# Attention inside an eight-core layer: four of nine P tiles transposed by DMA, and masks by a branch

**Profile.** How to read it: one execution, slowest core, us unless ns; L and a number is a source line. 1 busy time by engine, 2 the same in 40 slices (tenths; PEclk the granted TensorE clock), 3 DMA queues, 4 the chain that set the end, 5 groups by cost and what they waited for, 6 DMA issues and landing times.

```text
span 1137.3 us, 21070 instructions; the slowest of 8 cores (1121.3 to 1137.3 us)
## 1 busy us (share of the span) xinstructions
PE 1062.7 (93%) x7084; PEld 568.1 (50%) x7084; DVE 736.0 (65%) x1286; ACT 469.4 (41%) x753; POOL 199.7 (18%) x212
## 2 busy tenths in 40 slices
PE   1898999999999979799999799999999999999998
PEld 1454444444444434344444577777767644444443
DVE  2782444678888757378882788888888656663111
ACT  2683333333333323121111799898898711110000
POOL 0011000000000000000000455656566500000000
PEclk9998999999999989999999999999999999999999
DMA  9888678845766897815101800504235260005221
GB/s 191 278 288 175 136 185 193 170 92 148 213 160 192 199 215 195 188 37 112 37 30 37 289 10 26 113 15 113 39 94 94 40 222 1 1 1 213 77 81 74
DMA packets 39880, 141.46 MB, mean 124 GB/s; under 512 B 4960, under 2 KB 9056, under 8 KB 35552
## 3 DMA queue, kind: packets, MB, share of 16 engines
q1 hardware_dynamic: 29792, 104.46, 28.7%
q0 software_dynamic: 9984, 35.66, 19.2%
HBM read 147.44 MB, written 26.21 MB: 153 GB/s over the span
## 4 chain that ended last, share of the span: by engine, by line
PE 77%; DMA 9%; issue 6%; ACT 4%; DVE 3%; POOL 0%; ACTq 0%; DVEq 0%; SPq 0%; POOLq 0%
PE ps L413 26%; PE ps L404 16%; PE ps L591 10%; PE ps L506 10%; PE ps L526 4%; DMA RW<-wqkv 4%; PE ps L540 3%; PE ps L485 3%; DMA RC<-rrT 2%; PE ps L488 2%; DVE RW L845 2%; DMA vhbm<-stg 2%; ACT RC L694 1%; PE ps L435 1%; ACT RW L688 1%
## 5 line engine op out<-in xcount | busy, mean ns | idle before, releaser
L413 PE MATMUL ps<-RA,RW 128*128 128x512 bf16 x1536 | 337.3, 383 | 10.1 <-ACT sq L657 7.0
L413 PEld LDWEIGHTS ps<-RA,RW 128*128 128x128 bf16 x1536 | 151.2, 99 | 195.7 <-issue 17.9
L404 PE MATMUL ps<-RW,RA 128*128 128x512 bf16 x1024 | 227.7, 383 | 0.0
L845 DVE TENSOR_SCALAR_CACHE_REDUCE RW<-ps 128x1152 f32<-128x1152 f32 x128 | 172.7, 1349 | 28.6 <-PE ps L494 24.9
L404 PEld LDWEIGHTS ps<-RW,RA 128*128 128x128 bf16 x1024 | 100.5, 99 | 120.0 <-issue 4.7
L374 POOL TENSOR_SCALAR RW<-RW,rinv 128x1152 bf16<-128x1152 bf16 x86 | 105.2, 1223 | 184.7 <-DVE rinv L859 184.1
L506 PE MATMUL ps<-RB,RC 128*128 128x512 bf16 x512 | 112.3, 379 | 0.0
L688 ACT ACTIVATE RW<-RW,negm 128x1152 bf16<-128x1152 f32 x86 | 108.5, 1261 | 0.0
L787 DVE TENSOR_TENSOR ps<-ps,sq 128x512 f32<-128x512 f32 x90 | 62.6, 696 | 65.7 <-ACT sq L657 65.6
L654 ACT ACTIVATE RB<-ps,qkw_s 128x512 bf16<-128x512 f32 x64 | 44.0, 687 | 124.0 <-PE ps L413 117.1
L355 POOL DMA_DIRECT2D RW<-wqkv x48 | 25.9, 556 | 390.0 <-PE ps L413 322.1
(11 more groups left out here) (90 smaller groups left out, 1226.7 us busy)
## 6 DMA issues: line engine op xcount, KB each, us to landing
RW<-wqkv POOLq DMA_DIRECT2D x48, 512.0 KB, 14.5
RB<-x_all SPq DMA_DIRECT2D x16, 1024.0 KB, 7.3
RB<-wfT SPq DMA_DIRECT2D x24, 512.0 KB, 5.0
RB<-rrT SPq DMA_DIRECT2D x24, 512.0 KB, 6.8
ffhbm<-stg SPq DMA_DIRECT2D x16, 512.0 KB, 8.1
RA<-x_all SPq DMA_DIRECT2D x8, 1024.0 KB, 9.1
RB<-wo POOLq DMA_DIRECT2D x16, 512.0 KB, 5.2
y<-sq SPq DMA_DIRECT2D x32, 256.0 KB, 2.5
```

What stands on the lines that cost most here:

```text
L404: m = e.matmul(bank(g % 3), xlnT(d, 128 * t, 128), wslot(b)[:, 512 * d:512 * (d + 1)], start=(d == 0), stop=(d == 15))
L413: m = e.matmul(bank(g % 3), wslot(b)[:, 512 * d + 128 * hh:512 * d + 128 * (hh + 1)], xlnT(d, tok, 512), start=(d == 0), stop=(d == 15))
L845: e.tensor_scalar(out=sm(i), in0=scores(i), scalar1=-1.0, scalar2=None, op0=ALU.mult, op1=ALU.min, accum_out=negm[:, i % 4:i % 4 + 1]).the ...
```

**Timings so far.**

| what | value |
|---|---|
| profiled execution's own time | 1138.88 us |
| its span, slowest core (core 5) | 1137.3 us |
| span of core 0; the other seven | 1121.3 us; 1130.2 to 1137.3 us |
| TensorE busy | 1062.7 us (93%) |
| VectorE busy | 736.0 us (65%) |
| ScalarE busy | 469.4 us (41%) |
| GpSimd busy | 199.7 us (18%) |
| reduction of the scores (VectorE, L845) | 128 x 1349 ns |
| exponential (ScalarE, L688) | 1261 ns each |
| copy of four transposed tiles (ScalarE, L681) | 128 x 587 ns |
| copy of five transposed tiles (VectorE, L852) | 128 x 491 ns |
| scaling of the rows (GpSimd, L374) | 1223 ns each |

**Task.**

```python
x = x + attn(layernorm(x))       # hidden 2048, 16 heads of 128, rmsnorm and rope on q and k
    # mask = (q_idx >= k_idx) & (q_idx - k_idx <= 1023); softmax(q k^T / sqrt(128)) v, then @ Wo
x = x + ffn(layernorm(x))        # ternary-quantized input times (ternary weight + variation)^T
```

**Change tried.** SyncE transposes tiles 5 to 8 of P by one transposing transfer of 128 x 512 bf16 a step; TensorE transposes tiles 0 to 4. The copy of those five is done by VectorE in even steps and by ScalarE in odd ones. P and its transpose have six buffers each instead of three and two, the product with V follows six steps behind instead of four, and its output has two banks. The loads that SyncE issued during attention are issued by ScalarE at fixed steps. TensorE reads a flag once and takes one of two copies of the stage: with a halo it adds only the mask of the first and of the last tile; without one (core 0) it writes the mask in place of the scores of halo tiles.

```diff
+PVLAG = 6
+V_BACK_AT = {8: 0, 24: 1, 56: 2}
+X_BACK_AT = {62: 4, 66: 5, 72: 0, 80: 1, 104: 2, 112: 3}
...
+    prob_at = [RW[:, 2176 + 1152 * i:2176 + 1152 * (i + 1)] for i in range(6)]
+    pT_at = ([RW[:, 13952 + 1152 * i:13952 + 1152 * (i + 1)] for i in range(2)]
+             + [stg[:, 1152 * i:1152 * (i + 1)] for i in range(3)] + [sqb[:, 0:1152]])
...
+    def evac_by_act(n):
+        return n % 2 == 1
...
# SyncE
+            for n in range(NSTEP):
+                e.wait_ge(p_out, n + 1)
+                if n >= 6:
+                    e.wait_ge(pv_mm, n - 5)
+                e.dma_start_transpose(out=pT(n)[:, 640:1152].rearrange("p (l q) -> p l q", q=128),
+                                      in_=prob(n)[:, 640:1152]).then_inc(p_T[n % 6], 16)
+            e.wait_ge(pv_mm, NSTEP)
...
# TensorE
+            def s_part(n, base, k0, k1, halo):
+                p, j = divmod(n, NQ)
+                cut = min(max(NQ - j, k0), k1) if not halo else k0
+                masked = [(0, mask_first)] if k0 == 0 and cut == 0 else []
+                if k1 == 9:
+                    masked.append((8, mask_last))
+                if cut > k0:
+                    m = e.matmul(ps[:, base + 128 * k0:base + 128 * cut], ident[:], mask_all[:, 0:128 * (cut - k0)],
+                                 start=True, stop=cut == k1)
+                if cut < k1:
+                    m = e.matmul(ps[:, base + 128 * cut:base + 128 * k1], q_ap(n), kT(HEADS[p], 128 * (j + cut), 128 * (k1 - cut)),
+                                 start=cut == k0, stop=not masked)
+                for i, (u, mask) in enumerate(masked):
+                    m = e.matmul(ps[:, base + 128 * u:base + 128 * (u + 1)], ident[:], mask, start=False, stop=i == len(masked) - 1)
+                return m
...
+            def s_last(n, halo):
+                if n % 2 == 0:
+                    s_part(n, 0, 8, 9, halo).then_inc(s_mm, 1)
+                else:
+                    s_part(n, 1408, 0, 1, halo).then_inc(s_mm, 1)
...
+                    n = i - PVLAG
+                    if 0 <= n:
...
+                        e.wait_ge(p_T[n % 6], 16 * (n // 6 + 1))
...
+                        if n % 4 == 0 and n >= 8:
+                            e.wait_ge(o_out, n // 4 - 1)
+                        o = 3072 + 512 * (n // 4 % 2) + 128 * (n % 4)
...
+                        for l in range(5):
+                            m = e.transpose(psb[:, 5120 + 128 * l:5248 + 128 * l], prob(n)[:, 128 * l:128 * (l + 1)], ident[:])
+                        m.then_inc(t_pe, 1)
...
+            r = e.value_load(role[0:1, 0:1])
+            with e.If(r == 0):
+                attention(False)
+            with e.Else():
+                attention(True)
...
# ScalarE
+                if 0 <= n < NSTEP and evac_by_act(n):
+                    e.wait_ge(t_pe, n + 1)
+                    if n >= 6:
+                        e.wait_ge(pv_mm, n - 5)
+                    e.copy(pT(n)[:, 0:640], bankb(5, 640)).then_inc(ta_out, 1)
                 if i < NSTEP:
                     e.wait_ge(s_max, i + 1)
-                    if i >= 3:
-                        e.wait_ge(t6_pe, i - 2)
+                    if i >= 6:
+                        m = i - 6
+                        e.wait_ge(t_pe, m + 1)
+                        e.wait_ge(p_T[m % 6], 16 * (m // 6 + 1))
...
+                if i in V_BACK_AT:
+                    c = V_BACK_AT[i]
+                    if c == 0:
+                        e.wait_ge(pj_mm, END)
+                    e.dma_start(out=RA[:, VBASE[c]:VBASE[c] + 8192], in_=vhbm[c]).then_inc(v_back[c], 16)
...
+                if i in X_BACK_AT:
+                    j = X_BACK_AT[i]
+                    if j not in (4, 5):
+                        e.wait_ge(pv_mm, 64 + 32 * (j // 2))
+                    x_load(j)
+            x_load(6)
+            x_load(7)
```

More of the change, by code:

```diff
@@ L68, in build_nc @@
     sin_d = nc.dram_tensor("sinT", [128, 2048], F32, kind="ExternalInput").ap()
-    mask_d = nc.dram_tensor("mask", [128, 2176], BF16, kind="ExternalInput").ap()
+    role_d = nc.dram_tensor("role", [1, 1], mybir.dt.int32, kind="ExternalInput").ap()
+    mask_d = nc.dram_tensor("mask", [128, 1280], BF16, kind="ExternalInput").ap()
     y_d = nc.dram_tensor("y", [NQ * 128, D], F32, kind="ExternalOutput").ap()
@@ L102, in build_nc @@
     thr = sb("thr", [128, 4], F32)
+    role = sb("role_s", [1, 1], mybir.dt.int32)
     ps = nc.alloc_psum_tensor("ps", [128, 4096], F32).ap()
@@ L172, in fo @@
         return stg[:, 512 * (u % 8):512 * (u % 8 + 1)]
-    mask_first = [RW[:, 128 * j:128 * (j + 1)] for j in range(NQ)]
-    mask_halo = RW[:, 1024:2048]
-    mask_last = RW[:, 2048:2176]
+    mask_first, mask_last, mask_all = RW[:, 0:128], RW[:, 128:256], RW[:, 256:1280]
     def sm(n):
@@ L184, in build_nc, with evac_count @@
     sqb = sq.bitcast(BF16)
+    prob_at = [RW[:, 2176 + 1152 * i:2176 + 1152 * (i + 1)] for i in range(6)]
+    pT_at = ([RW[:, 13952 + 1152 * i:13952 + 1152 * (i + 1)] for i in range(2)]
+             + [stg[:, 1152 * i:1152 * (i + 1)] for i in range(3)] + [sqb[:, 0:1152]])
     def prob(n):
-        if n % 3 == 2:
-            return sqb[:, 0:1152]
-        return RW[:, 13952 + 1152 * (n % 3):13952 + 1152 * (n % 3 + 1)]
+        return prob_at[n % 6]
     def pT(n):
-        return stg[:, 1152 * (n % 2):1152 * (n % 2 + 1)]
+        return pT_at[n % 6]
+    def evac_by_act(n):
+        return n % 2 == 1
+    def evac_count(n):
+        return (n + 2) // 2, (n + 1) // 2
     VBASE = [0, 8192, 24576]
@@ L220, in sem @@
         return nc.alloc_semaphore(name)
-    c_in = [sem(f"c_in{i}") for i in range(4)]
+    c_in = [sem(f"c_in{i}") for i in range(5)]
     x_in = [sem(f"x_in{i}") for i in range(4)]
@@ L245, in build_nc @@
     s_mm, s_max, p_exp, p_rcp, p_out = (sem(n) for n in ("s_mm", "s_max", "p_exp", "p_rcp", "p_out"))
-    t5_pe, t6_pe, t5_out, t6_out, pv_mm, o_out = (sem(n) for n in ("t5_pe", "t6_pe", "t5_out", "t6_out", "pv_mm", "o_out"))
+    t_pe, tv_out, ta_out, pv_mm, o_out = (sem(n) for n in ("t_pe", "tv_out", "ta_out", "pv_mm", "o_out"))
+    p_T = [sem(f"p_T{i}") for i in range(6)]
     wo_in = [sem(f"wo_in{i}") for i in range(4)]
@@ L266, in _ @@
             e.dma_start(out=qkw[:], in_=qkw_d).then_inc(c_in[3], 16)
+            e.dma_start(out=role[:], in_=role_d).then_inc(c_in[4], 16)
             e.wait_ge(w_in[0][2], 16)
@@ L311, in _ @@
             e.wait_ge(pj_mm, V3)
-            e.dma_start(out=RW[:, 0:2176], in_=mask_d).then_inc(mask_in, 16)
+            e.dma_start(out=RW[:, 0:1280], in_=mask_d).then_inc(mask_in, 16)
             e.wait_ge(k_rope, 32)
@@ L467, in q_ap, with s_wide @@
                 return qT(p, 128 * j, 128)
-            def s_wide(n):
+            def s_part(n, base, k0, k1, halo):
                 p, j = divmod(n, NQ)
+                cut = min(max(NQ - j, k0), k1) if not halo else k0
[11 more added lines that the diff above has]
+                return m
+            def s_wide(n, halo):
                 if n == 32:
@@ L476, in s_wide @@
                 base, l0 = (0, 0) if n % 2 == 0 else (1408, 1)
[L477 to L494, removed]
+                s_part(n, base, l0, l0 + 4, halo)
+                s_part(n, base, l0 + 4, l0 + 8, halo)
+            def s_last(n, halo):
[3 more added lines that the diff above has]
+                    s_part(n, 1408, 0, 1, halo).then_inc(s_mm, 1)
             e.wait_ge(mask_in, 16)
@@ L498, in _ @@
             e.wait_ge(k_rope, 32)
-            s_wide(0)
-            s_last(0)
-            s_wide(1)
             def wo_part(n, p0, p1):
@@ L509, in wo_part @@
                     m.then_inc(wo_mm, 1)
[L511 to L551, removed]
@@ new lines, in attention @@
+            def attention(halo):
+                s_wide(0, halo)
+                s_last(0, halo)
+                s_wide(1, halo)
+                for i in range(NSTEP + PVLAG):
+                    if i + 1 < NSTEP:
+                        e.wait_ge(s_max, i + 1)
+                        s_last(i + 1, halo)
+                    n = i - PVLAG
+                    if 0 <= n:
+                        p, j = divmod(n, NQ)
+                        h = HEADS[p]
+                        nv, na = evac_count(n)
+                        e.wait_ge(tv_out, nv)
+                        if na:
+                            e.wait_ge(ta_out, na)
+                        e.wait_ge(p_T[n % 6], 16 * (n // 6 + 1))
+                        if n in (32, 64, 96):
+                            e.wait_ge(v_back[n // 32 - 1], 16)
+                        if n % 4 == 0 and n >= 8:
+                            e.wait_ge(o_out, n // 4 - 1)
+                        o = 3072 + 512 * (n // 4 % 2) + 128 * (n % 4)
+                        for l in range(9):
+                            m = e.matmul(ps[:, o:o + 128], vtile(h, j + l),
+                                         pT(n)[:, 128 * l:128 * (l + 1)], start=(l == 0), stop=(l == 8))
```

(67 more changed lines are left out.)

**Forecast.** The prediction took a loop between VectorE's reduction and TensorE's last tile to bound each attention step. Saving 17 to 26 us in turns, less 3 to 8 us for late transfers, it forecast 1121 us, between 1106 and 1148 us.

**Outcome.** The edit cost 3.0% of the run time.

The changed kernel takes 1176.36 us (median of 4 runs, 1167.5 to 1178.25) against 1139.01 us before: 1.0303 times as long, 95% interval 1.027 to 1.0337. The range forecast ended at 1148 us, and the forecast was faster.

What follows compares the result with a forecast made beforehand.

Steps and rivals of the forecast that it cites:

- The turn's floor: In attention, the loop of VectorE's reduction and TensorE's last tile: one undisturbed turn takes 1.97 us, untouched by the change.
- the term for late transfers: In attention steps where transposing transfers come late beside the big loads: 3 to 8 us off the saving.
- The load's rate: DMA during attention: a 2 MB load takes 16.2 us to land, so a 128 KB transfer needs 1.0 us a turn.
- The strongest way to the other side: Transposing transfers at 2.5 us each set every attention step, 128 times 0.38 us more, about 1188 us; slower had chance 0.22.
- The forecast's saving in the turns: Over 128 attention turns, 0.13 to 0.20 us less each, 17 to 26 us, from work removed around the loop.

**Why the prediction was wrong.**

The main cause: the transposing transfers and the big loads hold each other up, and the attention stage stalls for the transfers that come late. With those loads left out the kernel took 1131.0 us instead of 1176.36 us, 45 us less, and its 127 turns (a turn is the time from one step's reduction on VectorE to the next) lasted 255.4 to 255.6 us on a core with a halo, where the changed kernel's lasted 277.4 to 306.4 us. With the loads kept and the transposing transfers replaced by plain copies of the same tile, so that four of nine tiles stay untransposed, it took 1136.12 us.

- **The turn's floor was read rightly.** The prediction saw a loop between VectorE's reduction and TensorE's last tile, 1.97 us a turn, that the change does not touch. Undisturbed turns of the changed kernel take 1.98 us, and with the loads left out the mean on a core with a halo was 2.01 us. The prediction put the mean turn at 1.92 to 1.99 us; its lower end lies below the undisturbed 1.97 us that it had read, and no row stood for it.

- **The step that failed is the term for late transfers.** It was put at 3 to 8 us. It measured 20.6 to 49.3 us a core (what the turns over 2.5 us exceed 2.0 us by), and the slowest core's sum counts. The estimate took a transfer as so many bytes at a load's rate, 1.0 us for 128 KB, and gave it several turns. Without loads that is safe: with the loads left out a transposing transfer landed in a median of 2.4 us. Beside a V load of 2 MB two of them landed in 14.8 and 16.0 us, and one turn took 10.75 us. The estimate had no row on a transposing transfer, and it let the transfer and the load share at full rate, while in 6 us of that V load the core moved only 60 GB/s.

- **The load's rate was misread too, without harm to the sum.** The prediction took 16.2 us for a load of 2 MB. It is the median of three V loads that SyncE issued within 0.9 us in the kernel before, and that landed in 10.2, 16.2 and 22.6 us (core 5). The three together, 6 MB, had landed 23.5 us after the first was issued, so at their common rate 128 KB is 0.5 us and not 1.0 us.

- **The strongest way to the other side was right in its outcome and wrong in its form.** It had a transposing transfer set every turn, at 2.5 us each, a price that no row stood for, and came to 1188 us. That this lies near the measured 1176.36 us is luck. With the loads left out a transfer did land in a median of 2.4 us, but the turns stayed at 2.01 us, since most transfers (91 of 127 on core 6) were issued before the one ahead of them had landed. In the changed kernel the loss lies in 9 to 17 of 127 turns, around the loads, so a mean duration could not have shown it.

- **It is the transposing form that does the harm, not 128 KB more on the queues.** With plain copies of the same tile, the same bytes and the same loads, the kernel took 1136.12 us and the long turns cost 1.1 to 8.6 us a core. Plain copies came late too, up to 11.8 us, but the transposing transfers up to 26.2 us. The loads were held up with them: a Wo load of 512 KB landed in a median of 13.7 us where the slowest core lost most, against 5.2 us before. A transposing transfer has 544 packets under 512 B, a plain copy 128 larger ones. With two tiles in place of four a transfer has 288 such packets, takes nearly the same time on SyncE's queue (1.15 us, 1.19 us with four tiles, 0.47 us for a plain copy), and the long turns cost 3.1 to 11.8 us; so the time on that queue alone is not the cause. The Trainium skill, DMA: Bandwidth & Descriptors, section Queues, rings and completion order, says that each DMA engine goes round the queues that have work, a packet at a time. By that rule many small packets beside a load's large ones get a small share. The plain copies' result agrees with it, if the Trainium skill's packets are those that the profile counts, but the rule does not say why the load nearly stops as well, and no run changed the packets' size alone. Why the two together move so little stays open.

- **The masks alone gave nearly all the gain in the turns.** The kernel before with the branch alone had turns of 257.4 to 258.0 us on the cores with a halo, against 269.5 to 270.2 us before. The whole change, with all loads out of its way, came to 255.5 us, only 2 us better: at 2.03 us the mean turn was already near the floor of 1.97 us. What the transposing transfers give without the branch was not run. The prediction summed these parts and did not ask which of them was already enough.

- **The branch's entry was left out of the sum.** From the last projection matmul to the first of attention TensorE waits 0.93 us before, 5.0 to 5.4 us in the changed kernel on the cores with a halo, 1.7 us on core 0, and 8 to 11 us where three V loads are issued at the same moment. With the branch alone it ate most of the 12 us that the masks gave, and the kernel took 1136.24 us, no difference that can be told. The Trainium skill, Runtime: NRT & Kernel Launch, section Instruction fetch mechanics, says that a taken branch out of the window already fetched must first bring its code by DMA. The traces agree: on every core with a halo one packet of 16 KB of instructions ends 1.4 to 1.6 us ahead of the first matmul, and beside the V loads this packet itself starts late, 5.7 to 8.4 us into the gap instead of 2.5 to 2.8 us. Core 0, which takes the other copy, has no such packet. No run moved the fetch by itself.

- **The clock is a consequence.** After a stall nine small matmuls of the product with V take 1.12 us instead of 0.66 us, and from 880 to 920 us the granted clock is 0.75, between the levels of 1.2 and 2.4 GHz. With the loads left out TensorE has the same work in fewer microseconds and keeps 1.00 from 700 to 880 us.

Summed from the runs, without late transfers: from 270 us of turns to 255.5 us saves 14 us, the entry takes back 4.3 us, and the kernel with the loads left out was indeed some 9 us faster than before. The forecast's saving in the turns, 17 to 26 us, was thus somewhat too large as well.

**What to carry to other kernels.**

When work moves from an engine to DMA, size it against the worst stretch and not the mean: list the loads that run meanwhile, and ask how late a transfer may come beside the largest of them before the step that reads it stops. Before freeing an engine, find the loop that sets a turn, and ask which part of the change already brings the turn down to it; the rest can buy little (2 us here) and adds its risk. A branch round a long unrolled stage has an entry price, which belongs into the sum.

**What was not expected of the hardware.**

- A transposing transfer of 128 x 512 bf16 between SBUF regions has 544 packets under 512 B, takes 1.19 us on SyncE's queue, and without loads lands in a median of 2.4 us; beside loads it landed in up to 16.0 us in the stretch shown and 26.2 us on another core. The loads suffer as well: for 6 us of a V load the core's DMA moved 60 GB/s.
- Entering the copy of the stage that the cores with a halo take cost TensorE 5.0 to 5.4 us, and 8 to 11 us while three loads of 2 MB were running; each time it ended 1.4 to 1.6 us after a packet of 16 KB of instructions.
